# First table in one pipelined block, with the structure of the edge list beside it and inside the open max pass

**Trace summary.** One profiled execution on the slowest core, in us unless ns is written; L12 is line 12 of the kernel. 1 busy time (PEld: TensorE's weight loads), 2 busy tenths in 40 slices (PEclk: granted clock), 3 DMA queues, 4 the chain that ended last, 5 costly groups with the idle time before them and its releaser, 6 DMA issues. The chain is left out here.

```text
span 5253.8 us, 121054 instructions
## 1 busy us (share of the span) xinstructions
PE 3336.8 (64%) x44777; PEld 2778.3 (53%) x44778; DVE 3570.2 (68%) x7933; ACT 1233.4 (23%) x1847; POOL 2174.5 (41%) x2082
## 2 busy tenths in 40 slices
PE   0554444333599747699776998769963555019991
PEld 0343333322499722599625997249963555018881
DVE  3569998873655359755497554975543998458885
ACT  0111111111266410366303663026630000000000
POOL 0677777761111110411204111141114777877772
PEclk9765555556799879899898998889985555559995
DMA  3458888880377529677597774977743776444441
GB/s 67 105 156 258 258 252 278 261 259 13 129 280 284 183 73 263 229 282 279 167 254 228 281 284 168 258 233 276 284 165 105 219 221 211 135 130 125 123 117 45
DMA packets 475102, 1042.52 MB, mean 198 GB/s; under 512 B 79929, under 2 KB 261647, under 8 KB 443800
## 3 DMA queue, kind: packets, MB, share of 16 engines
q1 hardware_dynamic: 390488, 885.19, 52.3%
q0 software_dynamic: 66368, 119.17, 9.0%
q10 hardware_dynamic: 17856, 32.51, 1.6%
HBM read 816.33 MB, written 225.20 MB: 198 GB/s over the span
## 5 line engine op out<-in xcount | busy, mean ns | idle before, releaser
L733 POOL DMA_INDIRECT rows<-table,idx_now x1568 | 1578.6, 1007 | 522.7 <-issue 455.4
L1382 DVE TENSOR_TENSOR me<-hi_hot,e 128x2000 bf16<-128x2000 bf16 x720 | 820.6, 1196 | 625.0 <-DMA hi_hot<-m_d 507.7
L1410 ACT COPY mix<-ps 128x500 f32<-128x500 f32 x960 | 952.0, 1153 | 692.1 <-PE ps L1442 690.4
L1442 PEld LDWEIGHTS ps<-me,lo_hot 128*128 128x128 bf16 x28800 | 778.8, 96 | 78.7 <-DVE me L1382 39.2
L1442 PE MATMUL ps<-me,lo_hot 128*128 128x50 bf16 x28800 | 785.3, 186 | 48.0 <-DVE me L1382 36.3
L1458 PE MATMUL ps<-mix,y 128*128 128x240 f32 x3000 | 646.1, 369 | 1.3 <-issue 1.2
L1458 PEld LDWEIGHTS ps<-mix,y 128*128 128x128 f32 x3000 | 555.9, 190 | 36.4 <-issue 2.9
L1507 POOL DMA_INDIRECT agg<-by_item,to_node x120 | 158.6, 1321 | 890.9 <-ACT by_item L1399 854.3
L1063 DVE TENSOR_SCALAR lo_hot<-iota_l,lo_s 128x128 bf16<-128x128 bf16 x2400 | 411.7, 284 | 0.0
L1855 DVE SCALAR_TENSOR_TENSOR prod<-hi_b,hi_p,ps 96x784 bf16<-96x784 bf16 x384 | 391.4, 1020 | 4.0 <-PE ps L1880 2.1
L1209 PE MATMUL ps<-ident,rows 128*128 128x128 f32 x784 | 202.3, 409 | 298.3 <-DMA rows<-table,idx_now 291.0
(11 more groups left out here) (406 smaller groups left out, 4667.0 us busy)
## 6 DMA issues: line engine op xcount, KB each, us to landing
lo_hot<-l_d SPq DMA_DIRECT2D x240, 1280.0 KB
hi_hot<-m_d SPq DMA_DIRECT2D x240, 500.0 KB
l_d<-lo_hot SPq DMA_DIRECT2D x120, 640.0 KB
lo_b<-lo_d SPq DMA_DIRECT2D x192, 392.0 KB, 6.5
hi_b<-hi_d SPq DMA_DIRECT2D x192, 294.0 KB, 5.3
scan_d<-back SPq DMA_DIRECT2D x196, 256.0 KB, 3.8
ahead<-rows ACTq DMA_DIRECT2D x124, 256.0 KB
early<-ahead SPq DMA_DIRECT2D x124, 256.0 KB, 2.7
```

The lines of the kernel that those rows point to most:

```text
L733: nc.gpsimd.indirect_dma_start(out=self.rows[:, t, :], out_offset=None, in_=table, in_offset=bass.IndirectOffsetOnAxis(ap=self.idx_now[:, ...
L1382: last = v.tensor_tensor(me[:, s, n], hi_hot[:, s], self.e3[:, n, ch * CI:(ch + 1) * CI].rearrange("p (n t) -> p n t", t=2).unsqueeze(2).t ...
L1410: nc.scalar.copy(mix[:, g % 2, :, :, b * BI:(b + 1) * BI].rearrange("p h r i -> p i h r"), ps[:, at:at + BI * HIREL].rearrange("p (i h r) ...
L1442: last = nc.tensor.matmul(ps[:, at:at + HIREL], lo_hot[:, s, item, :], me[:, s, part, item // 2, :, item % 2], start=part == 0, stop=part ...
```

**Starting point.**

| what | value |
|---|---|
| median of 3 runs | 5259.72 us (5256.49 to 5260.69) |
| profiled execution, its own time | 5255.57 us |
| its span | 5253.8 us |
| busy: PE, DVE, ACT, POOL | 3336.8, 3570.2, 1233.4, 2174.5 us |
| first load of inputs issued | 5.25 us |
| row structure on VectorE begins | 46.92 us |
| first gather of the max pass | 149.90 us |
| first scan of the max pass | 157.54 us |
| gathers of the pass from 400 to 500 us | 79 |
| VectorE busy from 400 to 500 us | 99.3 us |

**Computes.**

```python
h = x @ W_in_w + W_in_b
diff = h[src] - h[dst]
seg_max = jax.ops.segment_max(diff, dst, num_segments=n)
counts = jax.ops.segment_sum(jnp.ones_like(dst, jnp.int32), dst, num_segments=n)
max_diff = jnp.where((counts > 0)[:, None], seg_max, 0.0)
h = jnp.concatenate([h, max_diff], axis=-1) @ W_upd_w + W_upd_b
h = h @ W_out_w + W_out_b
x = layer_norm(x + h, ln1_g, ln1_b)
...
```

**Patch.**

- The list copies, the load of x and `w_in`, the edge loads and all later weights are issued on one queue in the block of the first table, each kind with a semaphore of its own.
- x turned, times W_in, and turned back becomes one block, pipelined over 7 banks of 512 columns; ScalarE alone reads PSUM there, and each bank of the table is stored as it comes.
- VectorE meanwhile makes the row structure (`_segments`) and the gather indices `idx_a`.
- The block of the max pass is then opened and its gathers begin; the structure by tiles (`_by_tile`) runs inside that open block, in stages that meet for SP, PE and DVE only. The part that needs no ranks runs on VectorE while ranks are stored and read back by tile.
- The load of `w1_b` moves to the attention layer.

```diff
-        self.load([(cur[:], by_b(self.dstx[1:EP + 1])), (prev[:], by_b(self.dstx[0:EP])), (nxt[:], by_b(self.dstx[2:EP + 2])),
-                   (self.w1_b[:], by_b(self.w1x))])
...
+    def _segments(self, dve, cur, prev, nxt):
...
+        dve.wait_ge(self.edges_in.sem, self.edges_in.at)
...
+        dve.wait_ge(self.src_turned.sem, 1)
+        link(nc.vector.tensor_copy(self.idx_a[:].rearrange("p (c t) -> p c t", c=CH), ps[:, 6 * BANK:8 * BANK].rearrange(
+            "p (c e) -> p c e", e=P)[:, 0:CH, 0:CT]))
...
-        self.load([(by_b(rank_d), rank[:]), (by_b(self.neg_d), neg16[:])])
...
+        with self.stage() as block:
+            @block.sync
+            def _(sp):
+                stored = self.loaded.at + 32
+                sp.dma_start(by_b(rank_d), self.rank[:]).then_inc(self.loaded.sem, 16)
+                sp.dma_start(by_b(self.neg_d), self.neg16[:]).then_inc(self.loaded.sem, 16)
+                sp.wait_ge(self.loaded.sem, stored)
+                sp.dma_start(rank_c[:], by_c(rank_d)).then_inc(self.loaded.sem, 16)
+                sp.wait_ge(self.loaded.sem, stored + 16)
+
+            @block.vector
+            def _(dve):
+                without_ranks(lambda ins: self.link(dve, ins))
...
             self.load([(window_d.rearrange("o (c t) -> t c o", c=CH), window[:].unsqueeze(2)),
-                       (by_c(self.lo_d), lo16[:]), (by_c(self.hi_d), hi16[:]), (by_c(self.rel_d), rel16[:])])
-        self.load([(self.window[:], window_d)])
-        self.src_a, self.hi_a = self.y[:, 0:TILES], self.y[:, TILES:2 * TILES]
-        self.c_to_a([(self.rel_a[:], rel_f), (self.src_a[:], src_f), (self.hi_a[:], hi_f)])
+                       (by_c(self.lo_d), lo16[:]), (by_c(self.hi_d), hi16[:]), (by_c(self.rel_d), rel16[:])], wait=False)
+        self.c_to_a([(self.rel_a[:], rel_f), (self.hi16_a[:], hi_f)])
+        self.load([(self.window[:], window_d)], arrived=True)
...
-                    self.turn(t1, x)
-                    self.linear_t(h_t, [(w_in[:], t1)], b_in[:])
-                    self.turn(y, h_t)
-                    self.store_table(y)
-                self.max_pass(self.table)
+                self._ring()
+                with ExitStack() as blocks:
+                    with self.scope():
...
+                        with self.scope():
+                            self._first_table(h_t, w_in, b_in, later, by_b, by_c, src_c, dst_c, next_c)
+                        block = blocks.enter_context(nc.Block())
+                        turned0 = self.rows_turned.at
+                        self._gathers(block, self.table, lambda pool, i, g: pool.wait_ge(self.rows_turned.sem, turned0 + i * NG + g + 1), stored=True)
+
+                        @block.scalar
+                        def _(sc):
+                            for g in range(NG):
+                                self._stage(0, g)
+                        self.open = block
+                        self._by_tile(by_c, src_c, dst_c, next_c)
+                    self.max_pass()
+                    self.open = None
+                self.number_nodes()
...
+    def _first_table(self, h_t, w_in, b_in, later, by_b, by_c, src_c, dst_c, next_c):
...
+            @block.sync
+            def _(sp):
+                for to, of in first:
+                    sp.dma_start(to, of).then_inc(self.listed.sem, 16)
...
+                    sp.wait_ge(self.listed.sem, self.listed.at)
+                    sp.dma_start(src_c[:], by_c(self.srcx)).then_inc(self.src_in.sem, 16)
...
+                for b in range(NBANK):
+                    i = slice(4 * b, 4 * b + len(tiles(b)))
+                    sp.wait_ge(self.y_made.sem, b + 1)
+                    sp.dma_start(table[:, i, :], view(y)[:, i, :]).then_inc(self.table_kept.sem, 16)
+                    self.table_kept.up(16)
+                sp.wait_ge(self.rest_in.sem, self.rest_in.at)
+                sp.wait_ge(self.table_kept.sem, self.table_kept.at)
...
+            @block.tensor
+            def _(pe):
+                pe.wait_ge(self.x_in.sem, self.x_in.at)
+                for s in range(NBANK + 2):
...
+                    if s == 2:
+                        pe.wait_ge(self.src_cast.sem, 1)
+                        for c in range(CH):
+                            last = nc.tensor.transpose(ps[:, 6 * BANK + c * P:6 * BANK + c * P + CT], src_f[:, c, :], self.ident[0:CT, 0:CT])
+                        last.then_inc(self.src_turned.sem, 1)
+                pe.wait_ge(self.rank_scanned.sem, 1)
...
+            @block.scalar
+            def _(sc):
+                for s in range(NBANK + 2):
+                    if s < NBANK:
+                        lo, hi = bank(s)
+                        sc.wait_ge(self.x_turned.sem, s + 1)
+                        nc.scalar.copy(t1[:, lo:hi], ps[:, x_bank(s):x_bank(s) + hi - lo]).then_inc(self.t1_made.sem, 1)
...
```

More of the change, by code:

```diff
@@ L203, in link, with load @@
         eng.wait_ge(self.dve_chain.sem, eng_wait)
-    def load(self, pairs, wait=True):
+    def load(self, pairs, wait=True, arrived=False):
         with self.stage() as block:
@@ L513, in edge_lists @@
         self.m_d = self.dram("m_d", [P, ITEMS * HIREL], BF16)
+    def edge_lists(self, ends, zi):
+        nc, a = self.nc, self.a
         pad = EP - E
[L515 to L523, removed]
         row = lambda v: v.rearrange("(a n) -> a n", a=1)
         wide = lambda v: v.rearrange("(a n) -> a n", a=16)
[L526 to L527 removed]
+        first = [(wide(self.dstx[1:E + 1]), wide(a["dst"])), (wide(self.srcx[0:E]), wide(a["src"])), (row(self.srcx[E:]), zi[:]),
+                 (row(self.dstx[0:1]), ends[0:1, 0:1]), (row(self.dstx[E + 1:EP + 2]), ends[0:1, 1:])]
+        pairs = [(wide(self.wx[0:E]), wide(a["edge_weight"])),
                  (wide(self.w1x[0:E]), wide(a["edge_weight1"].rearrange("n o -> (n o)"))),
[L529 to L530 removed]
                  (row(self.wx[E:]), self.zeros[0:1, 0:pad]), (row(self.w1x[E:]), self.zeros[0:1, 0:pad])]
@@ L535, in edge_lists @@
                    self.zeros[:, 0:2 * HEADS].unsqueeze(1).to_broadcast([P, NT, 2 * HEADS]))]
-        self.load(pairs)
+        return first, pairs
     def edge_structure(self):
@@ L573, in _edge_structure @@
-    def _edge_structure(self, by_b, by_c):
-        nc = self.nc
-        cur, prev, nxt = (self.sb(n, [P, J], I32) for n in ("cur", "prev", "nxt"))
-        self.load([(cur[:], by_b(self.dstx[1:EP + 1])), (prev[:], by_b(self.dstx[0:EP])), (nxt[:], by_b(self.dstx[2:EP + 2])),
-                   (self.w1_b[:], by_b(self.w1x))])
+    def _segments(self, dve, cur, prev, nxt):
+        nc, ps = self.nc, self.ps
         b = dict(self.b, start=self.sb("start", [P, J]), end=self.sb("end", [P, J]))
-        ones, zeros = self.sb("ones_j", [P, J]), self.sb("zeros_j", [P, J])
-        self.cut_col = self.sb("cut_col", [P, 2, HEADS])
-        rank = self.sb("rank", [P, J])
+        ring = self.rows[:].rearrange("p t f -> p (t f)")
+        ones, zeros = ring[:, 0:J], ring[:, J:2 * J]
+        rank, neg16 = self.rank, self.neg16
@@ L584, in _edge_structure @@
         off = self.sb("off", [P, 1])
-        neg16 = self.sb("neg16", [P, J], BF16)
         rev = lambda t: t[:, ::-1]
[L588 to L634, removed]
@@ new lines, in _segments @@
+        link = lambda ins: self.link(dve, ins)
+        link(nc.vector.memset(ones, 1.0))
+        link(nc.vector.memset(zeros, 0.0))
+        dve.wait_ge(self.edges_in.sem, self.edges_in.at)
+        low, high = self.row_end[:, 0:1], self.row_end[:, 1:2]
+        link(nc.vector.tensor_scalar(low, cur[:, J - 1:J], P - 1, None, ALU.bitwise_and))
+        link(nc.vector.tensor_scalar(high, cur[:, J - 1:J], 7, None, ALU.logical_shift_right))
+        link(nc.vector.tensor_copy(off[:], high))
+        link(nc.vector.scalar_tensor_tensor(out=off[:], in0=low, scalar=float(NT), in1=off[:], op0=ALU.mult, op1=ALU.add))
@@ new lines, in _segments @@
+        link(nc.vector.tensor_copy(low, off[:]))
+        link(nc.vector.tensor_tensor(b["start"][:], cur[:], prev[:], ALU.not_equal))
+        link(nc.vector.tensor_tensor(b["end"][:], cur[:], nxt[:], ALU.not_equal))
+        link(nc.vector.tensor_scalar(b["go_f"][:], b["start"][:], -1.0, 1.0, ALU.mult, ALU.add))
+        link(nc.vector.tensor_scalar(b["go_g"][:], b["end"][:], -1.0, 1.0, ALU.mult, ALU.add))
+        link(nc.vector.tensor_scalar(b["neg_f"][:], b["start"][:], -BIG, None, ALU.mult))
@@ new lines, in _segments @@
+        link(nc.vector.tensor_tensor_scan(out=rev(b["open_g"]), data0=rev(b["go_g"]), data1=zeros, initial=1.0,
+                                          op0=ALU.mult, op1=ALU.add))
+        link(nc.vector.tensor_scalar(b["cut_f"][:], b["open_f"][:], BIG, -BIG, ALU.mult, ALU.add))
+        link(nc.vector.tensor_scalar(b["cut_g"][:], b["open_g"][:], BIG, -BIG, ALU.mult, ALU.add))
+        link(nc.vector.tensor_tensor_scan(out=rank[:], data0=ones, data1=b["start"][:], initial=0.0,
+                                          op0=ALU.mult, op1=ALU.add))
```

(184 more changed lines are left out.)

121 lines of the change are left out of this document (35 added, 86 removed).

**Estimate beforehand.** The prediction took the serial, barrier-closed stages ahead of the max pass to set the end. First scan 66 us earlier plus about 4 us from round 0 gave 5260 - 70 = 5190 us, range 5168 to 5215.

**Outcome.** Change in run time: -1.5%.

| | before | after |
|---|---|---|
| median, first comparison | 5258.1 us (4 runs, 5249.55 to 5260.69) | 5171.76 us (4 runs, 5169.06 to 5187.83) |
| ratio, 95% interval | | 0.9846, 0.9834 to 0.9858 |
| median, all comparisons of this study | 5253.6 us (26 runs, 5239.00 to 5271.68) | 5172.5 us (9 runs, 5165.54 to 5187.83) |
| span of the profiled execution | 5253.8 us | 5166.7 us |
| busy: PE, DVE, ACT, POOL | 3336.8, 3570.2, 1233.4, 2174.5 us | 3326.0, 3561.5, 1237.5, 2173.7 us |

The change made the kernel faster by 86 us in the first comparison, and by 81 us over all runs. Busy times are nearly the same: the work was not made less, it was moved beside other work.

A forecast was written before the change was run, and what follows sets the result against it.

The forecast's parts named there:

- All that stands ahead of the pass sets the end: Before the max pass: barrier-closed stages, mostly leaving engines idle, release the first gather at 149.90 us; the pass starts only behind them.
- The edge rows are there at 30 us, row structure and casts take 22 us, and the first block closes at 51: First block: edge rows at about 30 us, some 19 us row structure plus 3 us casts on VectorE, close at about 51.
- the table fits beside it: First block: the table, some 20 us of PE and ACT from 25 us, fits beside the row structure.
- The 39 us from there to the first scan: After the first block: tile structure, stores, two turns, window load and masks take about 39 us; first scan at about 91.
- Gathers start 98 us earlier, but only the scans count: Start of max pass: first gather at about 52 instead of 149.9 us, but only the 70 us of the scans count.
- A full ring makes round 0 about 4 us shorter: Max pass, round 0: with the ring full it no longer waits for gathers; its 26.8 us shrink by about 4.
- What follows keeps its rate: Later rounds: VectorE with TensorE, then GpSimd at 79 gathers in 100 us, keep their rate; behind the pass nothing changes.
- The strongest counter-case: Max pass: tighter coupling of gathers, masks and scans stretches 31 work rounds by 2.6 us each, ending at 5270; no separate chance.
- The sum: 70 us less, so 5190 us: Whole kernel: first scan 66 us earlier and round 0 about 4 shorter; 5260 - 70 = 5190 us.

**Why the prediction was right, and where its sizes were off.**

The kernel before spent 157.5 us on a chain of stages, each closed by a barrier or a waited load, until the first scan of the max pass. The change overlaps the first table with the row structure (the edge list's structure by rows, on VectorE), and the transfer of the ranks with most of the tile structure (the same by tiles: 20.5 of its 23.7 us). **The main cause of the measured gain is that the first scan of the pass comes 71.5 us earlier (157.54 to 86.09 us; 72.3 us in a second profile of the changed kernel), and the whole kernel follows it one to one.** With added memsets that held back the rounds of the pass (turns, masks and scans) by 41.5 and 86.4 us, while the 16 gathers that fill the ring came as early as ever, the time rose by 45.6 and 89.2 us. The measured 5171.8 us lie only 4 us above the lower end of the forecast range: the mechanism was right, the size was under-estimated.

- *All that stands ahead of the pass sets the end.* Right. With the table made again behind the row structure, the first scan and the last round of the pass came 22.2 us later than in the second profile of the changed kernel (107.52 against 85.29 us for the scan), and the median 25.8 us (interval 14 to 37).
- *The edge rows are there at 30 us, row structure and casts take 22 us, and the first block closes at 51.* Too long by 6 us (its own terms add up to 52, not 51): the rows had landed at 26.3, VectorE, busy since 22.20, had done the casts and two memsets mostly before that and began on the rows at 27.1, and the block closed at 45.1. This term was mis-sized: the first scan moved by 71.5 us, not by 66. That the table fits beside it was right, with little room: its last store had landed at about 44 us, and VectorE was done at 44.65. The 39 us from there to the first scan were 41.0, of which the tile structure took 20.5 beside the rank transfer and 2.7 behind it, as forecast (20 and 2.5).
- *Gathers start 98 us earlier, but only the scans count.* Right. The gathers started 103.7 us earlier, filled the ring by 69 us, and stood for 15.9 us. With gathers begun only when the rounds open (81.3 us), 9.9 us came back of the 35 us of delay.
- *A full ring makes round 0 about 4 us shorter.* Right: 23.1 against 26.8 us. From the first scan to round 3 every kernel whose ring was full took 49.4 to 50.0 us (the changed one; with the table behind the row structure; with memsets; with the edge rows loaded last). The two whose gathers begin just ahead of the scans took 53.8 (the kernel before) and 55.0 us.
- *What follows keeps its rate.* Right: 935.0 and 935.6 us from round 3 to the last round, 4106.9 and 4106.8 from there to the end, in the second profile of the changed kernel and that of the kernel before. The strongest counter-case, work rounds stretched by more coupling, did not occur.
- *The sum: 70 us less, so 5190 us.* The time was 5171.8 us, 86 us less than before, inside the range. Of the 16 us between the forecast 70 and these 86, 6 are the mis-sized first block. The other 10 or so belong to no step: over all comparisons the difference was 81 us (5253.6 against 5172.5), in the second profile 76.7. The kernel before ran between 5239.0 and 5271.7 us in 26 executions, and eight profiles, of the kernels before and after and of the altered ones, needed 4094.5 to 4112.3 us for the rest of the program from the last round of the pass on, which was the same but for one load. Of the eight, the three short rests had 1427 to 1444 us at the lower of TensorE's two granted clocks (1.2 GHz), the five long ones 1455 to 1484 us. So the clock goes with this spread; whether it makes it, and why it differs between executions, stays open. About 5 us between the 81 us of the medians and the 76 or so of the traces stay unassigned, within the spread.

The gap between row and tile structure fell from 12.6 to 0.5 us because VectorE works on what needs no ranks while they are stored (45.12 us) and read back (49.04 us); the edge lists by tile, which it then needs, had been loaded in the first block (from 15.68 us), and no longer behind the ranks. The Trainium skill, "DMA: Bandwidth & Descriptors", section "Rules for kernel authors", has it as a rule: issue the transfer early, compute, and wait on its semaphore late. The trace agrees: the gap is 12.1 us shorter.

**What to carry to other kernels.**

Where a long pass stands behind a setup of serial stages, find the event that truly begins its chain (here the opening of the rounds, marked by the first scan, not the first gather) and count what an overlap does to that event; a producer that may run ahead by one ring gains the ring's fill (4 us here) and then waits. Loads that head the path go to the front of a shared queue (the edge rows, issued behind the others, came 12 us later), and a transfer through DRAM is hidden by work that doesn't need it. Before a difference of 10 us in 5200 is given a cause, profile the same kernel twice: the part of the program that no edit had touched moved by that much by itself.

**What the runs showed of the hardware.**

- From the last round of the pass on, code that is the same but for one load took 4094.5 to 4112.3 us over eight profiled executions, 18 us apart, and the kernel before differed by 33 us between its shortest and longest run. A move of 12 us in the first part could vanish in one profile (spans 5177.1 and 5177.0 us). The time went with TensorE's granted clock: 1427 to 1444 us at the lower level in the three shortest of the eight, 1455 to 1484 in the five longest.
- GpSimd's gathers slowed down beside some instructions of VectorE and not beside others. The timeline of both engines in the changed kernel:

```profile
49.24 1.09 DVE L645 CAST tile<-tile_f 112x896 bf16<-112x896 f32 x1
50.32 0.95 POOL L719 DMA_INDIRECT rows<-table,idx_now  x1 [0.30 <-issue]
50.36 1.09 DVE L646 CAST tile<-tile_f 112x896 bf16<-112x896 f32 x1
51.48 1.09 DVE L647 TENSOR_TENSOR tile<-tile_f,tile 112x896 bf16<-112x896 f32 x1
51.58 1.81 POOL L719 DMA_INDIRECT rows<-table,idx_now  x1 [0.30 <-issue]
...
66.97 0.94 POOL L719 DMA_INDIRECT rows<-table,idx_now  x1 [0.30 <-issue]
67.10 1.09 DVE L693 TENSOR_TENSOR rel_f<-rank_c,base_f 112x896 f32<-112x896 f32 x1
```

  Beside a cast with one input a gather took 0.95 us; one that began while a tensor_tensor with two inputs was running took 1.81. What counted was which began first: the four gathers that began inside such an instruction of 1.09 us took 1.52 to 1.81 us, while two that had begun 0.13 and 0.27 us ahead of one took 0.94 and 1.05. The second profile of the changed kernel has the same durations. The Trainium skill, "GPSIMD Engine Reference", section "Key points", names contention with VectorE instructions that read two inputs from SBUF; the trace agrees for the four. It cost nothing here, since the ring was full 16 us before a place came free.
- A memset of 128 x 1024 f32 takes 0.91 us, but 74 of them on the same tile, each waiting for the last, start every 1.19 us, with 0.28 us idle between them.
